# A new prologue for an 8-core attention and LSTM kernel: batch 0's keys projected stacked, its row scores first

## The edit

The slots now run from 0 on, and all that came before is one written-out prologue. Batch 0's keys are projected with a weight whose columns are stacked three times (`WK3`), so that they come out of TensorE on 96 partitions and are split in place, with no copy to DRAM; `scores` of batch 0 follow after its own row scores alone. In slot `s`, row scores are now those of batch `s + 1` (and two of batch `s + 2`), turn and keys those of `s + 3`, queries and values those of `s + 2`. The scaling of the recurrent weights, the first state and the `live` column are made by ScalarE in place of VectorE, the bias parts by ScalarE and GpSimd. Batch 1's rows are normalised half by VectorE and half by ScalarE. The weight loads are split anew and shared out between two queues. The gate matmuls of the residuals move from the prologue into slots 0 and 1. Fillers stand in the prologue ahead of batch 0's work and in the slots from 6 on. The end (`last_step`) is the same, but for a filler of at most 384 columns. The diff, cut to its core:

```diff
+MOD_FIRST = 2
+LOADS = {"w_a": (AT["W_uk"][0], AT["in_c"][1]), "w_mod": (AT["wmod"][0], AT["wmod"][0] + MOD_FIRST * C),
+         "w_mod2": (AT["wmod"][0] + MOD_FIRST * C, AT["wmod"][1]), "w_causal": (AT["causal_a"][0], AT["causal_b"][1]),
+         "w_rest": (AT["wfT"][0], AT["bias"][1])}
...
+        SET_WQ, SET_WK3, SET_WK = range(1, 4)
+        SET_A, SET_VE, SET_KE, SET_WV = range(1, 5)
         def has(b):
             return 0 <= b < B
         def k_ready(e, b):
-            e.wait_ge(k_in[b % KBUF], 16 * PARTS * (b // KBUF + 1))
+            if b == 0:
+                e.wait_ge(S["kd_low"], NG)
+            else:
+                e.wait_ge(k_in[b % KBUF], 16 * PARTS * (b // KBUF + (b % KBUF > 0)))
...
+        def kd_bank(g):
+            return psY_all if g == 2 else psB[:, g % 3]
...
+        def value_bank(b):
+            return psB[:, 1] if b == 0 else psY_all if b == 1 else psM[:, 0]
+        def first_row(b):
+            return 0 if b < 3 else 2
...
             sp.dma_start(W64[:, :], w64).then_inc(S["w64_in"], 16)
-            for b in range(1, 3):
+            for b in range(3):
                 sp.dma_start(X[:, b], xk[b]).then_inc(x_in[b], 16)
+            load("w_causal")
+            load("w_mod2")
+            sp.dma_start(X[:, 3], xk[3]).then_inc(x_in[3], 16)
+            load("w_rest")
+            sp.dma_start(X[:, 4], xk[4]).then_inc(x_in[4], 16)
...
+            keys_out(1)
+            keys_in(1)
+            maxima_in(0)
+            sp.wait_ge(S["ones_rows"], 1)
+            for i in range(2, KBUF):
+                sp.dma_start(Kst[i][STACK:STACK + MAX_ROWS].bitcast(f32),
+                             Kst[0][STACK:STACK + MAX_ROWS].bitcast(f32)).then_inc(S["ones_in"], 16)
+            keys_out(2)
+            keys_in(2)
...
             ones_rows(0, 2)
             power(0)
-            pool.wait_ge(S["rstd1"], 1)
-            ones_rows(2, 4)
+            power(1)
+            stack_queries(0, 0, 2, "q_first")
+            stack_queries(0, 2, NG)
+            normalise(2)
+            stack_queries(1)
+            normalise(3)
...
+            def normalise_rows():
+                act.wait_ge(x_in[1], 16)
+                act.wait_ge(S["shift_done"], 1)
+                for t in range(2, NT):
+                    last = act.activation(xn[:, 1, t], X[:, 1, t], ACT.Identity, bias=shift[:, t:t + 1],
+                                          scale=rstd[:, 1, t:t + 1])
+                last.then_inc(S["xn_act"], 1)
+            def high_stacked(g):
+                act.wait_ge(S["kd_made"], g + 1)
+                act.activation(Kst[0][0:STACK, g], kd_bank(g)[0:STACK], ACT.Copy).then_inc(S["kd_high"], 1)
...
+            act.wait_ge(S["set_mm"], 1)
+            act.activation(A_T[:, :], psA[:, 1, 0:C], ACT.Copy).then_inc(S["set_values"], 1)
+            act.wait_ge(S["set_mm"], 2)
+            act.activation(VE[:, :], psB[0:KVL, 1, C:2 * C], ACT.Copy).then_inc(S["set_values"], 1)
+            act.wait_ge(S["set_mm"], 3)
+            act.activation(KE[:, :], psB[0:KVL, 0, 0:C], ACT.Copy).then_inc(S["set_values"], 1)
+            act.wait_ge(S["set_mm"], 4)
+            act.activation(WV[:, :], psY_all[:, 0:C], ACT.Copy).then_inc(S["set_values"], 1)
...
+            def set_state():
+                act.wait_ge(S["w_rest"], 16)
+                for name, factor in (("wfT", 0.5), ("wiT", 0.5), ("ufT", 0.25), ("uiT", 0.25), ("ucT", 0.5),
+                                     ("uoT", 0.5)):
+                    act.activation(w(name), w(name), ACT.Copy, scale=factor).then_inc(S["state_set"], 1)
+                act.activation(state[:, :], w("in_c").to_broadcast([128, TQ]), ACT.Copy, scale=2.0)\
+                    .then_inc(S["s_done"], 1)
+            def parts_of_biases(piece):
+                bias = w("bias")[0:BIAS_PARTS * 32]
+                middle, low = slice(32, 64), slice(64, 96)
+                if piece == 0:
+                    act.wait_ge(S["w_rest"], 16)
+                    act.activation(bias[:, 0:2 * C], bias[:, 0:2 * C], ACT.Copy, scale=0.5).then_inc(S["bias_done"], 1)
+                    act.wait_ge(S["bias_done"], 1)
+                    act.activation(bias_parts[:, :], bias, ACT.Copy).then_inc(S["bias_done"], 1)
...
+            modulate(0)
+            high_queries(0)
+            normalise_rows()
+            high_stacked(0)
+            modulate(1)
+            high_stacked(1)
+            high_keys(1)
+            high_stacked(2)
+            high_stacked(3)
+            live_ones()
+            set_state()
+            high_queries(1)
+            copy_maxima(0)
+            copy_values(0)
+            modulate(2)
+            copy_values(1)
+            high_keys(2)
...
+            def low_stacked(g):
+                r = slice(ROWS, 2 * ROWS)
+                dve.wait_ge(S["kd_high"], g + 1)
+                dve.tensor_tensor(Kst[0][r, g], kd_bank(g)[r], Kst[0][r, g].bitcast(f32), ALU.subtract)\
+                    .then_inc(S["kd_low"], 1)
+            def row_shift():
+                dve.wait_ge(S["rstd1"], 2)
+                dve.scalar_tensor_tensor(out=shift[:, :], in0=mv[:, 1, :, 0], scalar=-1.0, in1=rstd[:, 1],
+                                         op0=ALU.mult, op1=ALU.mult).then_inc(S["shift_done"], 1)
...
+            row_shift()
+            second_rows()
+            low_queries(0)
+            masks()
+            stats1(2)
+            low_stacked(0)
+            low_stacked(1)
+            reduce(0, 0)
+            reduce(0, 1)
+            low_keys(1)
+            low_stacked(2)
+            reduce(0, 2)
+            reduce(0, 3)
+            low_stacked(3)
+            for i in range(4, A_ITEMS):
+                reduce(0, i)
+            low_maxima(0)
+            low_queries(1)
+            stats1(3)
+            modulation(1)
+            low_keys(2)
+            residual_gates()
...
+            def stacked_keys(g):
+                pe.wait_ge(S["h_done"], 1)
+                pe.wait_ge(S["set_v"], SET_WK)
+                pe.wait_ge(S["set_values"], SET_WV)
+                if g == NG - 1:
+                    pe.wait_ge(S["kd_low"], 1)
+                mm(kd_bank(g)[0:STACK], WK3[:, g].rearrange("p a r -> p (a r)"), hT[:, 0]).then_inc(S["kd_made"], 1)
...
+            mm(psY_all[:, 0:C], W_dkv, VE[:, :]).then_inc(S["set_mm"], 1)
+            keep_clock_early(512)
+            pe.wait_ge(S["set_values"], SET_KE)
+            mm(psB[:, 0, C:2 * C], W_dkv, KE[:, :]).then_inc(S["set_mm"], 1)
             pe.wait_ge(S["w_mod"], 16)
             pe.wait_ge(S["silu_done"], 1)
             modulations(0, 2)
-            pe.wait_ge(S["set_v"], SET_KE)
-            mm(psB[:, 0, C:2 * C], W_dkv, KE[:, :]).then_inc(S["set_mm"], 1)
-            def residual_gates():
-                pe.wait_ge(S["gcol_done"], 5)
-                pe.wait_ge(S["set_values"], 2)
-                for j in range(2):
-                    for k in range(PAIRS):
-                        for i in range(2):
-                            last = mm(psB[i * TQ:(i + 1) * TQ, j, k * C:(k + 1) * C],
-                                      gcol[:, j, 2 * k + i:2 * k + i + 1].to_broadcast([128, TQ]), ident)
-                    last.then_inc(S["gate_made"], 1)
+            for _ in range(4):
+                keep_clock_early(512)
+            turn(0)
+            for _ in range(2):
+                keep_clock_early(512)
+            queries(0)
+            stacked_keys(0)
+            turn(1)
+            stacked_keys(1)
+            keys(1)
+            row_scores(0, 0)
+            row_scores(0, 1)
+            stacked_keys(2)
+            row_scores(0, 2)
+            row_scores(0, 3)
+            stacked_keys(3)
+            pe.wait_ge(S["w_mod2"], 16)
+            pe.wait_ge(S["mod_done"], 1)
+            modulations(2, 6)
+            row_scores(0, 4)
+            row_scores(0, 5)
+            queries(1)
+            row_scores(0, 6)
+            row_scores(0, 7)
+            turn_maxima(0)
+            values(0)
+            turn(2)
+            values(1)
+            keys(2)
...
+                def A(b, first, last):
+                    for i in range(first, last):
+                        if s >= 6:
+                            keep_clock_late(384)
+                        if has(b):
+                            row_scores(b, i)
+                def scores_of(i):
+                    if s >= 6:
                         keep_clock_late(384)
-                    if has(s + 2):
-                        if s < 0:
-                            keep_clock_early(256)
-                        row_scores(s + 2, i)
-                def scores_of(i):
-                    if s >= 4:
-                        keep_clock_late(384)
-                    if has(s):
-                        scores(s, i)
-                def values_of(first, last):
-                    if has(s - 1):
-                        for kb in range(first, last):
```

(120 more changed lines are left out.)

315 lines of the change are left out of this document (151 added, 164 removed).

## The program it belongs to

```python
mod = (silu(c) @ wmod).reshape(8, 6, 1, 128)
sa, ca, ga, sb, cb, gb = (mod[:, j] for j in range(6))
ga = (2 * (ga >= 0) - 1) * maximum(abs(ga), 0.25)   # gb alike
h = layernorm(x) * (1 + ca) + sa
k_eff = (W_dq.T @ W_uq.T @ W_uk).reshape(16, 8, 64)   # heads, head size, latent
v_eff = (W_uv.T @ W_o.T).reshape(64, 16, 8)
c_kv = h @ W_dkv.T
q = (h @ W_dq.T @ W_uq.T).reshape(B, T, 16, 8)
attn = softmax(causal(einsum(q, k_eff, c_kv) / sqrt(8)))
x = x + ga * einsum(attn, c_kv, v_eff)
h = layernorm(x) * (1 + cb) + sb
for xt in h:   # over the 8 batches, 512 tokens at a time
    f, i = sigmoid(xt @ wf.T + c @ uf.T + bf), sigmoid(xt @ wi.T + c @ ui.T + bi)
    c = f * c + i * tanh(xt @ wc.T + c @ uc.T + bc)
out = x + gb * tanh(h @ wo.T + c @ uo.T + bo)
```

## Where the time went without the edit

| | |
|---|---|
| median of 3 runs | 143.14 us (142.62 to 143.73) |
| the profiled execution's own time | 143.76 us |
| its span, on the slowest core (core 6) | 141.9 us (cores: 137.6 to 141.9) |
| TensorE (PE) busy | 120.1 us, 85% |
| VectorE (DVE) busy | 89.8 us, 63% |
| ScalarE (ACT) busy | 56.7 us, 40% |
| GpSimd (POOL) busy | 48.0 us, 34% |
| chain that ended last, by engine | PE 55%, DVE 23%, DMA 12%, issue 4%, ACT 3% |

### Its profile

One profiled execution on the slowest core, in us unless ns is written; L12 is line 12 of the kernel. 1 busy time (PEld: TensorE's weight loads), 2 busy tenths in 40 slices (PEclk: granted clock), 3 DMA queues, 4 the chain that ended last, 5 costly groups with the idle time before them and its releaser, 6 DMA issues.

```text
span 141.9 us, 3275 instructions; the slowest of 8 cores (137.6 to 141.9 us)
## 1 busy us (share of the span) xinstructions
PE 120.1 (85%) x1212; PEld 93.6 (66%) x1212; DVE 89.8 (63%) x352; ACT 56.7 (40%) x120; POOL 48.0 (34%) x45
## 2 busy tenths in 40 slices
PE   7398985988897978998996799999899979897880
PEld 2065663856565676696695389788687868785640
DVE  6657459168876978857968983968836250537023
ACT  2111253343212663564563365544445554520121
POOL 8491653928566175175080600500100010011000
PEclk9955599999869997799999689999999999999855
DMA  4993078939587853632732704360000000000002
GB/s 116 219 302 124 2 227 181 300 99 248 158 198 215 168 173 134 136 146 75 156 138 83 155 2 152 94 133 5 3 7 0 7 0 2 5 0 0 5 0 76
DMA packets 8145, 15.04 MB, mean 106 GB/s; under 512 B 896, under 2 KB 1600, under 8 KB 8128
## 3 DMA queue, kind: packets, MB, share of 16 engines
q1 hardware_dynamic: 7552, 13.27, 34.5%
q10 hardware_dynamic: 576, 1.55, 4.2%
HBM read 10.30 MB, written 4.46 MB: 104 GB/s over the span
## 4 chain that ended last, share of the span: by engine, by line
PE 55%; DVE 23%; DMA 12%; issue 4%; ACT 3%; SPq 1%; POOL 0%; DVEq 0%
PE psM L747 17%; PE psA L747 10%; PE psB L747 9%; PE psY L747 8%; DVE psA L506 5%; DMA Kst<-scratch 5%; DMA W<-w 4%; PE psG L894 3%; DMA scratch<-Kn 3%; PE psG L747 2%; DVE xn L609 2%; DVE bias_rest L600 2%; PE psM L757 2%; DVE Qn L495 1%; ACT Qn L362 1%
## 5 line engine op out<-in xcount | busy, mean ns | idle before, releaser
L506 DVE CUSTOM_DVE_ANT_0 psA<-psA,causal_a 128x256 f32<-128x256 f32 x64 | 35.5, 565 | 12.2 <-PE psA L747 11.6
L747 PE MATMUL psA<-Kst,Qst 96*128 96x256 f32 x64 | 27.2, 453 | 6.3 <-DVE bm L506 5.7
L380 ACT ACTIVATE P<-psB 128x512 f32<-128x512 f32 x40 | 23.8, 597 | 20.6 <-PE psB L747 20.6
L747 PE MATMUL psB<-Qst,Kst 98*128 98x256 f32 (+3 forms) x128 | 25.3, 311 | 0.0
L747 PEld LDWEIGHTS psB<-Qst,Kst 98*128 98x128 f32 x128 | 19.4, 197 | 3.1 <-issue 2.5
L294 POOL TENSOR_TENSOR Qst<-Qn,W 96x1024 fp32r<-96x1024 f32 x8 | 15.1, 1892 | 15.4 <-PE psB L747 12.5
L747 PEld LDWEIGHTS psA<-Kst,Qst 96*128 96x128 f32 x64 | 12.8, 206 | 10.5 <-DVE bm L506 8.7
L272 POOL TENSOR_TENSOR rstd<-varp,expo 128x4 f32<-128x4 f32 x8 | 8.1, 1013 | 25.4 <-DVE varp L485 25.4
L302 POOL TENSOR_TENSOR rstd<-varp,expo 128x1 f32<-128x1 f32 (+1 forms) x5 | 2.8, 569 | 40.7 <-DVE varp L552 40.7
L747 PE MATMUL psM<-share 128*128 128x384 bf16 (+2 forms) x46 | 13.9, 330 | 0.0
L747 PE MATMUL psM<-hT,WK 128*128 128x512 f32 x16 | 11.7, 825 | 1.1 <-ACT hT L340 1.1
(11 more groups left out here) (133 smaller groups left out, 192.3 us busy)
## 6 DMA issues: line engine op xcount, KB each, us to landing
Kst<-scratch SPq DMA_DIRECT2D x24, 256.0 KB, 4.2
scratch<-Kn SPq DMA_DIRECT2D x8, 512.0 KB, 4.0
X<-xk SPq DMA_DIRECT2D x8, 256.0 KB, 5.0
W<-w ACTq DMA_DIRECT2D x1, 768.0 KB, 10.3
W<-w ACTq DMA_DIRECT2D x1, 384.0 KB, 5.2
XO<-xo SPq DMA_DIRECT2D x1, 256.0 KB, 5.4
out<-XO SPq DMA_DIRECT2D x2, 128.0 KB, 1.8
W<-w ACTq DMA_DIRECT2D x1, 199.0 KB, 4.2
```

What stands on the lines that cost most here:

```text
L380: act.activation(P[b % 2][:, i], psB[:, (B_ITEMS * b + i) % 2], ACT.Exp, scale=SCALE)\
L506: dve.tensor_tensor_reduce(o, o, causal_a[:, 512 - n:512], 1.0, LOWEST, ALU.add, ALU.max, bm[:, b % 2, i:i + 1]).then_inc(S["a_reduced"], 1)
L747: return pe.matmul(o, l, r, start=start, stop=stop)
```

## Timing with the edit

Run time went up by 8.9%.

The change makes the kernel slower: 156.27 us (median of 5 runs, 155.21 to 156.75) against 143.56 us (142.62 to 144.75), ratio 1.089 (95% interval 1.081 to 1.098). In three of the five executions, the profiled one among them (155.2 us), the four cores of one die took some 1 to 2% longer than the others at a lower clock; the two others took 155.4 and 156.7 us.

A forecast was written before the change was run, and what follows sets the result against it. It took the kernel as latency-bound where the change acts (batch 0's key copies to DRAM and back), then TensorE as busy nearly throughout from the first exponential. 143.1 - 13.5 + 5 = 134.6 us, range 130.5 to 139.5.

The forecast's parts named there:

- The prologue: Before the slots: without batch 0's key round trip through DRAM, the first exponential comes at about 33.5 us, 13.5 us earlier.
- Net plus 5: In the slots: 11 us of added TensorE work less 6 us for fillers that go, net 5 us longer.
- TensorE's moved work (11 us): In the slots: row scores 3.4, queries 2.3, values 2.3, keys, transposes and gate columns 3; together 11 us more.
- fillers that go (6): Slots 4 and 5: 26 filler matmuls go, 8.6 us at the mean, counted as 6 because some is waiting.
- keys, transposes and gate columns: In the slots: one more batch of keys and transposes, and the gate columns, put at 3 us of TensorE.
- The strongest way to the other side: Three slots: late key copies of batches 1 to 3, 5 us each, end near 149 us; slower by over 1%: 0.04.
- Moving state and bias work off VectorE: VectorE's state and bias work was said to move to engines with room; no size given.

## Review

### Why the prediction was wrong

The forecast was 134.6 us, and the kernel took 156.3. Its two parts fared differently.

- **The prologue: right in its time, in part by luck.** The prediction let the first exponential come 13.5 us earlier, at 33.5 us, since batch 0's keys need no copy to DRAM and back and only one batch of row scores goes ahead. The trace after has it at 33.5 us on the slowest core (30.7 to 33.4 on the others), where it stood at 47.2. The way there was not as told: the maxima were to end near 29 us and ended at 26.8, and 3 to 4 us were to follow, where 6.7 did, because values of batches 0 and 1 and keys of batch 2 stood ahead in TensorE's and ScalarE's queues. The two errors about cancelled.
- **"Net plus 5" for the slots: the step that failed.** Slots 0 to 6 grew from 69.2 to 94.5 us, by 25.3. The prediction counted TensorE's moved work (11 us) less fillers that go (6), and took TensorE as busy nearly all the time, so that its busy time would be the time. Three things add up to the 25.3 us. TensorE is not busy for 13.7 us of the new slots against 4.9: 8.9 us, which the prediction put at nothing. Its busy time grew by 16.4 us. An estimate splits this: 5.1 us in slots 2 to 6, where the clock was the same, 1.4 in slot 0 (9.35 us busy against 7.9, both on cores at full clock, the first with VectorE's order altered) and 2 to 3 in slot 1 make 8 to 9 us of work in place of the 5 counted, and the other 7 to 8 us are matmuls stretched by half clock, which the prediction put at nothing as well. The 8 to 9 us of work alone would have left a gain, since the prologue gave 13.7. Of the terms for moved work, keys, transposes and gate columns were put at 3 us; their groups have 7.8 us more in the trace after, part of it at half clock.
- **The main cause: the new order in the slots, in which in-order engines wait for each other, with the half clock that comes with the waits.** In the trace after, slot 0 runs from turned rows over ScalarE, TensorE, ScalarE and VectorE to low keys, maxima, statistics and low maxima, one after the other; VectorE waits 21.4 us for row scores (7.8 before) and 10.8 us for high keys (0.2 before). Two runs moved time by order with the work held the same. In the changed kernel, VectorE's low keys put behind the last maxima and its statistics behind the low maxima gave 5.1 us (156.3 to 151.1), and the granted clock of the median core rose with it, from 0.88 to 0.90. In the kernel before, the row scores bunched in the first half of each slot, with VectorE's jobs in the order that this needs, cost 19.4 us (143.3 to 162.7), and the clock in the slots fell from 0.95 to 0.83. The first shows 5.1 of the 25 us directly. The second shows that order is able to cost as much as was lost; it is no proof that the rest of the 25 us is the same bunching, and its waits are others (TensorE for maxima, 11.5 us).
- **The clock: not counted in the prediction, and a real part of the loss.** TensorE's granted clock was 0.66 in slots 0 and 1 of the changed kernel. With VectorE's order altered, slot 0 took 13.4 us on four cores at full clock and 16.2 to 17.3 us on four at 0.70 to 0.79, in one execution. Over the five executions of the changed kernel itself, the seven cores with a mean clock of 0.909 or more took 145.1 to 148.5 us, the fifteen at 0.864 or less 152.1 to 154.5; this goes together and does not by itself say which brings which. Fillers are a poor test of it: those that brought slots 0 and 1 to 0.90 took TensorE's time themselves (up to 6.8 us busy), and gave 2.5 us of the two slots, 4.1 us on a typical core, and 1.2 us in the kernel's median; on the bunched kernel before, fillers gave 1.5 of its 19.4 us. The Trainium skill's page "TensorE: Matmul & The Clock Gate", section "HAM oscillation", reckons the penalty as half of the time at 1.2 GHz. By it the 26 - 7 = 19 us would cost 9.5 us here, an estimate. The pair of keys matmuls comes near the factor of two between the clocks (2.09 us against 1.14). Whole slots lost less than half of it: 3.9 us for 10.4 us at half clock in the slot 0 just named, some 3 us for 14 us at half clock in slots 0 and 1 of the bunched kernel. A slower matmul costs less where its engine would wait anyway.
- **The strongest way to the other side: right side, wrong mechanism.** It let the key copies of batches 1 to 3 come late and end the kernel at 149 us. No engine waits for a key copy in the slots after; the only wait for a DMA is 0.9 us, for the low maxima.
- **Moving state and bias work off VectorE** to ScalarE and GpSimd did take busy time off VectorE (89.8 to 85.9 us), which waited anyway. Bias parts on ScalarE also stood ahead of the high maxima in one variant; moving them to the slot's end together with VectorE's statistics gave 1.8 us there.
- **What stays open.** The best variant with order and fillers took 150.4 us, still 7 over the kernel before and 16 over the forecast. Setting the row scores apart did not help (152.5 and 150.6 us, against 150.4 without). So how much of the waits is this order, how much the shorter lead (a batch's maxima must be made and sent within the slot ahead of its scores), and whether another order would win back the 7 us, the runs do not tell.

The Trainium skill's "Perfetto Trace Analysis", section "Identifying the Most-Contended Engine", says that matmul busy share is a poor measure of how near TensorE is to its limit, and that the share of weight loads is, with the arithmetic done per time, a better one. The traces here don't tell the two apart: in the slots TensorE's busy share was 93% before and 85% after, and that of weight loads 76% and 68%. Neither showed ahead of the change what the order would cost.

### What to carry to other kernels

When work moves from a prologue into a steady pipeline, do not price it by the busy time of the busiest engine: write down the order of each in-order queue, and follow one slot's chain across the engines with durations from rows, since a job that waits holds back all behind it. Between a job and the job that needs its result on another engine, keep other work on both queues, and look at who waits for whom in the first slots as well as the steady ones. Fillers bring a clock up, but they stand in the queue themselves and don't bring back time that the order loses; to see what the clock costs, compare cores of one execution that had it and cores that had not.

### What the runs showed of the hardware that was not expected

- The clock followed the waiting: with the same 771 matmuls in the slots and the row scores bunched, the mean granted clock there went from 0.95 to 0.83, and six of eight cores stood at half clock for 20.5 us on end, from 49 to 51 us on.
- Cores that run the same program in one execution are granted half clock at different times, and it tells in their spans: from 0.70 to 1.00 in slot 0 of the changed kernel with VectorE's order altered (17.3 and 13.4 us).
- 16 fillers of 256 columns ahead of the row scores in the old prologue kept the clock of slot 0 (1.00 on seven of eight cores, 0.83 to 0.95 without them) and were worth nothing in time (ratio 0.9995, interval 0.996 to 1.003).
- With fillers in the changed kernel, a typical core gained 4.1 us and the slowest one only 1.2 us in the median: in each execution some core had a lower mean clock (0.88 to 0.91) than the typical one (0.94).
